# A three-stage graph network kernel: tile loads a round later, first groups' rows loaded ahead of the barriers

## Chip, cores and metric

One core of one Trainium2 chip (eight cores, one used). The metric is device time of the whole kernel in microseconds, median over runs.

## The reference

There are 50,000 nodes of 128 features, 12,500 random edges and one self loop per node, sorted by destination. Two graph convolutions with degree norms come first, then a message-passing layer; each block has a residual and a layer norm.

```python
# block 1, twice (W1,b1 then W2,b2)
hs   = h * norm_src[:, None]
agg  = segment_sum(hs[src_idx], dst_idx)
h    = relu(agg * norm_dst[:, None] @ W + b)
# after both: x = layernorm(x + h)
# block 2
edge_new = relu(concat([x[src], x[dst]]) @ We1 + be1) @ We2 + be2
agg      = segment_sum(edge_new, dst)
mesh_new = relu(concat([x, agg]) @ Wn1 + bn1) @ Wn2 + bn2
out      = layernorm(x + (x + mesh_new))
```

## The kernel before

**Groups and stages.** The nodes are cut into G = 98 groups of 512 (four node rows per partition, tiles of 128x4x128). A stage runs over all groups: stage 0 is the first convolution, stage 1 the second with its layer norm, stage 2 the message layer. A stage reads whole-graph tables in DRAM that the stage before wrote (`hs_tab`, then `x1_tab`; the profile prints both tables with names like `hs_tab` and `x_tab`), since an edge can point to any node. So there is a barrier between stages: `tables_complete` (L433) waits until every group's store of the last stage has landed, and every engine calls it.

**Self loops and edges.** Each group's own rows (its self loops) are loaded whole by SyncE (`load`, L800, tile `fx`). The few other edges come by indirect gathers from GpSimd (L917, tile `fr`) and are added by a product with one-hot matrices that VectorE makes (L1128 and L1165, `hot_set`).

**Stage 1, per group.** TensorE's `stage_a` transposes the group's rows (L1471), adds the edges (`sums`, L1457); ScalarE copies the result (L1311); `stage_b` multiplies by the weights (L1510 and L1512); ScalarE applies relu and norm (L1336); VectorE adds the residual (L1174), takes statistics (L1182, L1190); ScalarE takes the root (L1305), VectorE the reciprocal (L1154); both normalise (L1299, L1196); SyncE stores (L866). In `stage_a` before, TensorE waits for the one-hots, the rows and the gathers, and then transposes.

**Stage 2, per round.** Edge messages are computed in chunks of 128 edges, five groups ahead (`EDGES = 5`): `chunk_a` transposes the gathered rows (L1485), `chunk_b` multiplies (L1492 to L1494), ScalarE applies relu, VectorE splits the result into three bf16 parts (L1204 to L1208, `parted`), and SyncE stores the chunk into `msg_tab` (L853). The edges of a group do not start at a chunk's edge, so SyncE loads them again from `msg_tab` as two tiles at offsets read from a table (L822, L823; profile name `early<-msg_tab`); TensorE sums them by one-hots (L1457, bf16). A tile may reach into two later chunks (`AHEAD_CHUNKS = 2`). The self loops of the group go another way: `stage_a` transposes the rows (L1478), ScalarE copies (L1314), `stage_b` multiplies (L1517), ScalarE applies relu (L1374, `scaled`). Then VectorE adds both (L1242), TensorE does the node network (L1553, L1555, L1557, and L1545 after ScalarE's L1379), VectorE adds the residual and takes statistics (L1141 to L1149, `posted`), ScalarE normalises (L1299) and SyncE stores the output (L870).

**What sets the order.** Every engine runs its own hand-written software pipeline (`pipeline`, L394): `body(at)` is called for each round j, and `at(d)` is group j+d, or none outside 0 to 97. The first bodies and the last are written out, the ones between are a hardware loop of four bodies per turn. Engines are in order and meet only by semaphores. `after(eng, sem, at, back)` waits until the semaphore has counted group at.g - back; `landed` does so for DMAs. Buffers are four deep for DMA tiles, two deep for others.

In stage 2, TensorE's body j does `chunk_a(j+5)`, `stage_a(j+1)`, the sums of group j, the last product of j-1, `stage_b(j+1)`, `chunk_b(j+5)`, the first layer of the node network for j. VectorE's body j adds for j, makes the one-hots of j+2, takes the statistics of j-1 (these release `posted`), splits chunk j+5, inverts for j-2. SyncE's body j does, in this order:

 1. tile loads of group j-1: wait for the store of chunk j+1 (the first group waits for chunks 0 to 2), and until the tile's buffer is free (`rsum`)
 2. x rows and degree row of group j (L805, L848): wait for `posted` and `hid` of group j-4
 3. store of chunk j+2 (L853): waits for `parted`
 4. output store of group j-6 (L870): waits for `result`

The x rows of groups 0 to 3 are loaded before the pipeline, behind the barrier.

## Time and profile before

| | us |
|---|---|
| median of 3 runs (1416.49 to 1417.05) | 1416.55 |
| profiled execution | 1421.2 |
| its span | 1419.2 |

| engine | busy us | share of span |
|---|---|---|
| TensorE matmul | 1186.7 | 84% |
| VectorE | 1130.6 | 80% |
| ScalarE | 942.8 | 66% |
| GpSimd | 654.1 | 46% |

The page cuts the span into 40 slices of 35.5 us. Stage 0 ends near 451 us, stage 1 runs from there to 785, stage 2 to the end. GB/s moved in a slice: 205 to 216 in stage 0, 239 to 266 in stage 1 (mostly 264), 136 to 157 in stage 2 (mostly 155). VectorE shows 90% and more in every slice inside stage 1, TensorE in every slice of stage 2 but the first and the last.

How to read it: busy time is an average, and a matmul's end is modelled. What sets the end is read from waits, from the chain that ended last, and from the step from one round to the next of the same instruction.

### The profile page before, as it was taken

The numbers are of one execution on the slowest core, as the hardware profiler recorded it, in microseconds if no ns is written. First come the engines' busy times: TensorE is split into PE (matmuls) and PEld (weight loads), VectorE is DVE, ScalarE is ACT, GpSimd is POOL, SyncE is SP. The second block draws the span as 40 slices with busy tenths as digits, with TensorE's granted clock in tenths as the row PEclk, the third lists the DMA queues.
The fourth block names the chain that finished last, engine by engine and source line by source line (L and its number), as shares of the span: only waits on it lengthen the run. The fifth ranks groups of instructions, "written<-read, shape, count | busy, mean of one in ns | idle before, by whom it ended". The sixth has DMA issues, their size and how long they took to land.

```text
span 1419.2 us, 37296 instructions
## 1 busy us (share of the span) xinstructions
PE 1186.7 (84%) x7085; PEld 872.4 (61%) x7207; DVE 1130.6 (80%) x4520; ACT 942.8 (66%) x2684; POOL 654.1 (46%) x627
## 2 busy tenths in 40 slices
PE   1176999999997887777877599999999999999996
PEld 1142777777785766666666365666566666656663
DVE  6899888888885899999999377777777777777776
ACT  4202777777775777777778366766676666667666
POOL 3173777777301777767774532333333333323300
PEclk9987999999998999999999699999999999999999
DMA  1012677777765888888887445555555554555543
GB/s 37 12 24 73 171 212 210 211 216 214 205 188 162 244 264 265 264 260 264 266 263 239 123 136 157 151 152 155 154 153 154 157 150 152 156 156 149 156 141 114
DMA packets 190952, 245.79 MB, mean 173 GB/s; under 512 B 44075, under 2 KB 96705, under 8 KB 190904
## 3 DMA queue, kind: packets, MB, share of 16 engines
q1 hardware_dynamic: 169688, 218.95, 50.1%
q0 software_dynamic: 18816, 25.76, 7.8%
q10 hardware_dynamic: 2400, 0.59, 0.2%
q14 instruction: 36, 0.29, 0.1%
q8 instruction: 12, 0.20, 0.1%
HBM read 170.22 MB, written 87.77 MB: 182 GB/s over the span
## 4 chain that ended last, share of the span: by engine, by line
PE 26%; SPq 21%; DVE 18%; DMA 17%; issue 13%; ACT 4%; DVEq 0%; ACTq 0%; another core or an unknown queue 0%; POOL 0%; POOLq 0%
DMA msg_tab<-early 14%; PE pA L1457 8%; SPq L822 8%; SPq L823 6%; PE pB L1512 6%; PE pA L1471 5%; DVE fst L1182 3%; SPq L805 3%; SPq L848 2%; DVE fhot L1165 2%; DVE early L1174 2%; DVE early L1046 1%; ACT go L1299 1%; PE pC L1501 1%; DVE fmv L1190 1%
## 5 line engine op out<-in xcount | busy, mean ns | idle before, releaser
L917 POOL DMA_INDIRECT early<-in_x_dram,sidx x196 | 220.7, 1126 | 125.0 <-issue 91.6
L1512 PEld LDWEIGHTS pB<-w,aT 128*128 128x128 f32 x1568 | 205.9, 192 | 23.3
L1512 PE MATMUL pB<-w,aT 128*128 128x128 f32 x1568 | 206.6, 275 | 3.9
L917 POOL DMA_INDIRECT ga<-hs_tab,sidx x100 | 115.6, 1156 | 128.6 <-DMA hs_tab<-go 83.3
L1311 ACT COPY aT<-pA 128x512 f32<-128x512 f32 x196 | 114.9, 586 | 88.3 <-PE pA L1457 84.5
L1242 DVE TENSOR_TENSOR aT<-pC,early 128x512 f32<-128x512 f32 x98 | 67.8, 692 | 117.7 <-PE pC L1457 117.7
L917 POOL DMA_INDIRECT ga<-x_tab,dense_src x50 | 50.1, 1001 | 190.5 <-issue 168.1
L917 POOL DMA_INDIRECT late<-hs_tab,sidx x96 | 111.3, 1159 | 40.4 <-issue 40.4
L1299 ACT ACTIVATE go<-early,fnm,frs 128x128 f32<-128x128 f32 x300 | 125.8, 487 | 1.9 <-DVE fnm L1158 1.9
L1379 ACT ACTIVATE mT<-pC,bn1c 128x512 f32<-128x512 f32 x98 | 67.4, 688 | 87.7 <-PE pC L1557 44.1
L917 POOL DMA_INDIRECT late<-x_tab,dense_src x48 | 47.9, 998 | 167.8 <-issue 167.5
L1299 ACT ACTIVATE late<-early,fnm,frs 128x128 f32<-128x128 f32 x288 | 120.8, 487 | 0.7 <-DVE fnm L1158 0.6
L1336 ACT ACTIVATE z<-pB,ndst 128x128 f32<-128x128 f32 x392 | 110.2, 362 | 1.4 <-PE pB L1512 1.4
L1545 PE MATMUL pD<-wn,mT 128*128 128x128 f32 x784 | 103.8, 275 | 0.9 <-ACT mT L1379 0.8
L1517 PE MATMUL pB<-xT,wes 128*128 128x512 f32 x196 | 101.5, 600 | 0.9 <-ACT xT L1314 0.9
L1553 PE MATMUL pC<-xT,wn1a 128*128 128x512 f32 x196 | 100.3, 593 | 0.0
L1555 PE MATMUL pC<-aT,wf 128*128 128x512 f32 x196 | 100.1, 592 | 0.0
L1545 PEld LDWEIGHTS pD<-wn,mT 128*128 128x128 f32 x784 | 95.2, 192 | 3.0 <-ACT mT L1379 1.9
L1314 ACT COPY xT<-pA 128x512 f32<-128x512 f32 x98 | 57.4, 586 | 57.1 <-PE pA L1478 57.1
L1145 DVE BATCH_NORM_STATS2 fst<-early 128x6 f32<-128x128 f32 x392 | 85.5, 281 | 3.3
L1182 DVE BATCH_NORM_STATS2 fst<-early 128x6 f32<-128x128 f32 x392 | 84.6, 278 | 0.0
L1457 PE MATMUL pC<-early 128*128 128x256 bf16 x588 | 80.2, 273 | 0.1
(289 smaller groups left out, 3004.4 us busy)
## 6 DMA issues: line engine op xcount, KB each, us to landing
early<-in_x_dram SPq DMA_DIRECT2D x97, 256.0 KB
early<-msg_tab SPq DMA_DIRECT2D x196, 96.0 KB, 2.0
hs_tab<-go SPq DMA_DIRECT2D x50, 256.0 KB
gx<-hs_tab SPq DMA_DIRECT2D x50, 256.0 KB
x_tab<-go SPq DMA_DIRECT2D x50, 256.0 KB, 3.2
gx<-x_tab SPq DMA_DIRECT2D x50, 256.0 KB, 2.7
gx<-in_x_dram SPq DMA_DIRECT2D x49, 256.0 KB
out_dram<-go SPq DMA_DIRECT2D x49, 256.0 KB
```

The source lines that it names most:

```text
L822: first = sp.value_load(starts_i[0:1, bass.ds(g.g * 2 + h, 1)], min_val=0, max_val=EN)
L917: nc.gpsimd.indirect_dma_start(out=dest, out_offset=None, in_=(x, hs_tab, x1_tab)[s][:, :], in_offset=bass.IndirectOffsetOnAxis(ap=index, ...
L1182: last = nc.vector.bn_stats(fst[g.r][:, i, :], fy[g.r][:, i, :])
L1299: last = nc.scalar.activation(fo[g.r][:, i, :], fy[g.r][:, i, :], ACT.Identity, scale=frs[g.r][:, i:i + 1], bias=fnm[g.r][:, i:i + 1])
L1311: nc.scalar.copy(aT[g.b][:, :], pA[g.b][:, :]).then_inc(ph.evacuated, 1)
L1336: last = nc.scalar.activation((fo[g.r] if s == 0 else z[g.b])[:, i, :], pB[g.b][:, i * D:(i + 1) * D], ACT.Relu, scale=(nboth if s == 0 el ...
L1457: last = nc.tensor.matmul(halves(dest, h), rows[:, h, :], ones_of[:, h, :].rearrange("p (i q) -> p i q", i=B), start=first and h == 0, sto ...
L1512: last = nc.tensor.matmul(pB[g.b][:, i * P:(i + 1) * P], aT[g.b][:, i * P:(i + 1) * P], (w1 if s == 0 else w2)[:, :], start=False, stop=i ...
L1517: nc.tensor.matmul(pB[0][:, :], wes[:, :], xT[g.b][:, :], start=True, stop=True).then_inc(ph.mixed, 1)
L1545: last = nc.tensor.matmul(pD[g.b][:, i * P:(i + 1) * P], mT[g.b][:, i * P:(i + 1) * P], wn2[:, :], start=True, stop=True)
L1553: nc.tensor.matmul(pC[1][:, :], wn1a[:, :], xT[g.b][:, :], start=True, stop=False)
L1555: nc.tensor.matmul(pC[1][:, :], wf[:, :], aT[g.b][:, :], start=False, stop=False)
```

## The change

SyncE's tile loads of stage 2 move from group j-1 to group j-2 in body j; they wait for chunk j instead of chunk j+1. One semaphore increment is added there. SyncE's loads of the rows of groups 0 to 3 are issued in stage 1 and 2 before `tables_complete`, once the buffers are free and these groups' own rows have been stored; so are the first four root loads of stage 1 and degree rows of stage 2. The stores of the degree table and of the vector parts move behind these. ScalarE and TensorE compute the self loops of groups 0 and 1 of stage 2 (`stage_a`, `evacuate`, `stage_b`, `root_messages`) before their pipelines, TensorE without `tables_complete`, ScalarE with it behind them; `later` leaves these groups out of the pipeline. In stage 1, `stage_a` waits for one-hots and gathers only behind the transposes.

```diff
+        def later(g):
+            return g and not (isinstance(g.g, int) and g.g < 2)
...
# SyncE
                 ph = phases[s]
-                if s:
-                    tables_complete(sp, s - 1)
...
-                if s == 1:
-
-                    sp.wait_ge(f_deg16, 1)
-                    for c in range(4):
-                        m = min(P, G * B - c * P)
-                        sp.dma_start(deg16_tab[c * P:c * P + m, :], degT16[0:m, c, :]).then_inc(f_tabs, 16)
-
-                    sp.wait_ge(f_parts, 1)
-                    sp.dma_start(vpart_tab.rearrange("(o k) d -> o k d", o=1), vparts[:, :, :]).then_inc(f_parts_in, 16)
...
-                    if s == 2 and at(-1):
-                        g = at(-1)
-                        needed = [at(-1 + k) for k in range(AHEAD_CHUNKS + 1)] if isinstance(g.g, int) and g.g == 0 else [at(-1 + AHEAD_CHUNKS)]
+                    if s == 2 and at(-2):
+                        g = at(-2)
+                        needed = [at(-2 + k) for k in range(AHEAD_CHUNKS + 1)] if isinstance(g.g, int) and g.g == 0 else [at(-2 + AHEAD_CHUNKS)]
                         for c in needed:
                             if c:
                                 sp.wait_ge(ph.chunk_stored[c.r], 16 * c.u + 16)
+                        sp.sem_inc(held, 1)
                         after(sp, ph.rsum, g, 4)
                         sp.sem_inc(held, 1)
...
-                    if g and s == 2 and isinstance(g.g, int) and g.g < 4:
+                    if g and s and isinstance(g.g, int) and g.g < 4:
                         g = None
...
+                firsts = [At(k, k, 0) for k in range(4)]
+                if s:
+                    sp.wait_ge(phases[0].hot_set if s == 1 else phases[1].summed, G)
+                    for g in firsts:
+                        sp.wait_ge(phases[s - 1].stored[g.r], 16)
+                        load(g, fx, (x, hs_tab, x1_tab)[s], ph.x_in)
+                if s == 1:
+                    sp.wait_ge(phases[0].mixed, G)
+                    for g in firsts:
+                        sp.dma_start(fq[g.r][0:9 * B, :], root_tab.rearrange("(g i) k p -> g (i k) p", i=B)[bass.ds(g.g, 1)].rearrange("g q p -> (g q) p")).then_inc(ph.q_in[g.r], 16)
+                    sp.wait_ge(f_deg16, 1)
+                    for c in range(4):
+                        m = min(P, G * B - c * P)
+                        sp.dma_start(deg16_tab[c * P:c * P + m, :], degT16[0:m, c, :]).then_inc(f_tabs, 16)
+                    sp.wait_ge(f_parts, 1)
+                    sp.dma_start(vpart_tab.rearrange("(o k) d -> o k d", o=1), vparts[:, :, :]).then_inc(f_parts_in, 16)
                 if s == 2:
-                    for g in [At(k, k, 0) for k in range(4)]:
-                        load(g, fx, x1_tab, ph.x_in)
+                    for g in firsts:
                         sp.dma_start(fd[g.r][0:3, :], deg16_tab.rearrange("(g i) p -> g (i p)", i=B)[bass.ds(g.g, 1), :].to_broadcast([3, GN])).then_inc(ph.d_in[g.r], 16)
+                if s:
+                    tables_complete(sp, s - 1)
                 pipeline(sp, body, (3, 0, EDGES - 3)[s], lag, 2)
...
# ScalarE
-                if s:
+                if s == 1:
                     tables_complete(act, s - 1)
...
+                def root_messages(g, ph=ph):
+                    after(act, ph.mixed, g)
+                    after(act, ph.radd, g, 2)
+                    nc.scalar.activation(fs[g.b][:, :], pB[0][:, :], ACT.Relu, bias=be1c[:, 0:1]).then_inc(ph.scaled, 1)
...
-                    if at(1):
+                    if later(at(1)):
                         evacuate(at(1))
...
+                if s == 2:
+                    for g in (At(0, 0, 0), At(1, 1, 0)):
+                        evacuate(g)
+                    for g in (At(0, 0, 0), At(1, 1, 0)):
+                        root_messages(g)
+                    tables_complete(act, s - 1)
                 pipeline(act, body, (4, 2, EDGES)[s], (0, 2, 3)[s])
...
# TensorE
-                if s:
+                if s == 1:
                     tables_complete(pe, s - 1)
...
                 if s == 2:
                     pe.wait_ge(f_parts_in, 16 * 4)
+                    pe.wait_ge(phases[1].evacuated, G)
+                    pe.wait_ge(phases[1].scaled, G)
...
                     if s < 2:
-                        after(pe, ph.hot_set, g)
                         pe.wait_ge(ph.x_in[g.r], 16 * g.u + 16)
                         if s == 0:
+                            after(pe, ph.hot_set, g)
                             after(pe, ph.scaled_msg, g)
-                        else:
-                            landed(pe, ph.gathered, g, 2)
                         after(pe, ph.evacuated, g, 2)
                         for i in range(B):
                             nc.tensor.matmul(pA[g.b][:, i * P:(i + 1) * P], (v3(mT[g.b][:, :]) if s == 0 else fx[g.r])[:, i, :], ident[:, :],
                                              start=i == 0, stop=False, is_transpose=True, skip_group_check=True)
+                        if s == 1:
+                            after(pe, ph.hot_set, g)
+                            landed(pe, ph.gathered, g, 2)
...
+                if s == 2:
+                    for g in (At(0, 0, 0), At(1, 1, 0)):
+                        stage_a(g)
+                    for g in (At(0, 0, 0), At(1, 1, 0)):
+                        stage_b(g)
                 pipeline(pe, body, (5, 2, EDGES)[s], 1 if s == 2 else 0)
```

## Rows read from the trace of the kernel before

**Rows 1.** The page, part 4: the chain that ended last, shares by line.

```profile
DMA msg_tab<-early 14%; PE pA L1457 8%; SPq L822 8%; SPq L823 6%; PE pB L1512 6%; PE pA L1471 5%; DVE fst L1182 3%; SPq L805 3%; SPq L848 2%; DVE fhot L1165 2%; DVE early L1174 2%; DVE early L1046 1%; ACT go L1299 1%; PE pC L1501 1%; DVE fmv L1190 1%
```

**Rows 2.** Waits of SyncE's queue, 850 to 1400: for whom, total, times, longest.

```profile
SPq L820 <- DMA msg_tab<-early: 63.7, 66, 1.1
SPq L161 <- DMA msg_tab<-early: 13.5, 21, 0.7
```

**Rows 3.** Timeline of SyncE's queue, one round of stage 2: start us, us, what.

```profile
1008.63 0.37 SPq L853 DMA_DIRECT2D msg_tab<-early  x1
1009.27 0.35 SPq L870 DMA_DIRECT2D out_dram<-go  x1
1011.73 1.55 SPq L823 DMA_DIRECT2D early<-msg_tab  x2
1013.55 0.33 SPq L805 DMA_DIRECT2D late<-x_tab  x1
1014.08 0.30 SPq L848 DMA_DIRECT2D fd<-deg_tab  x1
1014.72 0.37 SPq L853 DMA_DIRECT2D msg_tab<-early  x1
```

**Rows 4.** Timeline of TensorE in stage 2; idle before and releaser in brackets.

```profile
830.49 0.38 PE L1485 MATMUL pA<-ident,ga 128*128 128x128 f32 x2
830.71 0.60 PE L1478 MATMUL pA<-ident,gx 128*128 128x128 f32 x4
...
841.85 0.66 PE L1478 MATMUL pA<-ident,late 128*128 128x128 f32 x4
...
854.89 0.65 PE L1478 MATMUL pA<-ident,gx 128*128 128x128 f32 x4 [0.80 <-DMA gx<-x_tab]
...
860.27 0.38 PE L1485 MATMUL pA<-ident,late 128*128 128x128 f32 x2
...
1388.17 0.66 PE L1478 MATMUL pA<-ident,late 128*128 128x128 f32 x4 [1.16 <-DMA late<-x_tab]
```

**Rows 5.** Stage 1, 480 to 770: waits, then VectorE's timeline, then the chain.

```profile
PE pA L1471 <- DVE fhot L1165: 45.6, 44, 1.2
...
DVE frs L1154 <- ACT fsd L1305: 12.7, 42, 0.5
...
482.52 0.68 DVE L1174 TENSOR_TENSOR early<-z,early 128x512 f32<-128x512 f32 x1
...
767.07 0.68 DVE L1174 TENSOR_TENSOR early<-z,early 128x512 f32<-128x512 f32 x1
...
706.39 0.63 PE pA L1471 x4
```

**Rows 6.** Timeline around the first barrier: gather of group 0, its sums.

```profile
455.72 1.00 POOL L917 DMA_INDIRECT ga<-hs_tab,sidx  x1 [0.30 <-issue]
...
461.21 1.91 PE L1457 MATMUL pA<-fhot,ga 128*128 128x256 f32 x4
```

**Rows 7.** DMA issues, 850 to 1400: KB each, median us from issue to landing.

```profile
early<-msg_tab SPq DMA_DIRECT2D x180, 96.0 KB, 2.0
...
late<-x_tab,dense_src POOLq DMA_INDIRECT x40, 2.7
```

**Rows 8.** Timeline around the second barrier: SyncE's queue and TensorE.

```profile
789.27 0.36 SPq L805 DMA_DIRECT2D gx<-x_tab  x1
...
794.31 0.66 PE L1485 MATMUL pA<-ident,ga 128*128 128x128 f32 x2 [16.07 <-DMA ga<-x_tab,dense_dst]
...
805.65 2.07 PE L1517 MATMUL pB<-xT,wes 128*128 128x512 f32 x2 [0.68 <-ACT xT L1314]
...
809.33 0.82 PE L1457 MATMUL pC<-early 128*128 128x256 bf16 x6
```

**Rows 9.** Timeline of one round in stage 2: sums, then VectorE's statistics.

```profile
1010.72 0.82 PE L1457 MATMUL pC<-early 128*128 128x256 bf16 x6
...
1015.14 0.38 DVE L1149 BATCH_NORM_AGGREGATE fmv<-fst 128x2 f32<-128x6 f32 x4 [0.16 <-DVE fst L1145]
```

## Prediction of the changed kernel's time

> **What bounds the kernel now.** I read first the shares of the chain of work that ended last: no line holds more than 14%, and the largest is the landing of a store into the message table, with SyncE's two tile-load lines at 8% and 6% behind it [rows 1]. Then SyncE's own waits inside stage 2: in 88 rounds it waited 63.7 + 13.5 = 77.2 us for that store, 0.88 us a round [rows 2]. Then one round of SyncE's queue [rows 3]: the chunk store goes out at 1008.63, the output store at 1009.27, the two tile loads start at 1011.73, the x load follows at 1013.55, the degree load at 1014.08, the next chunk store at 1014.72. So each round holds one whole landing, because the tile of a group waits for a chunk that SyncE stored a round earlier. Last, TensorE against that [rows 4]: 88 rounds from 841.85 to 1388.17 take 6.21 us each, while its work is shorter. In the unrolled start it steps from its chunk transposes to the next self-loop transposes in 0.22 us (830.49 to 830.71); in the loop it gets from self-loop transposes to chunk transposes in 5.38 us (854.89 to 860.27); together 5.60 us. Stage 2 is bound by SyncE, by 0.61 us a round.
>
> Stage 1 is another thing. A group takes (767.07 - 482.52)/87 = 3.27 us, TensorE's transposes of a group stand 45.6 us in all behind VectorE's one-hots, and VectorE itself waits 12.7 us for ScalarE's square root in 42 places [rows 5]. That is a ring over two groups: one-hots, transposes (0.63 us), sums, ScalarE's copy, normalisation and root, VectorE's reciprocal and the rest of its body, one-hots again. VectorE has almost no other idle time.
>
> **The change, part by part.** The sum is made on the profiled execution (span 1419.2 us, 1421.2 us in all). The median of the runs is 1416.55 us, 4.65 us less, and I take the difference off unchanged.
>
> *First gap.* SyncE now issues the four x loads right behind the last output stores instead of behind the message parts, then four root loads, then the four degree stores and the vector parts, which are past the barrier now. Nobody waits for the two tables in this stage; TensorE still waits until VectorE has made the parts, as before. TensorE transposes group 0 before the one-hots and the gathers are there. Its sums then wait for the second gather, issued at 455.72; gathers land 2.7 us after issue, so 458.4 instead of the 461.21 of before [rows 6, 7]. That is 2.8 us at group 0. Later groups are paced by GpSimd and then by VectorE, so I keep 2.0 us (0 to 2.8).
>
> *Stage 1, the order on TensorE.* The diff also moves the wait for one-hots and gathers behind the transposes, in every group. The 0.63 us of transposes leave the ring, about 0.1 us of weight load comes in: (6.54 - 0.53)/2 = 3.01 us a group. VectorE's own pace without its wait for the root is 3.27 - 12.7/87 = 3.12 us, and it decides. The gain is 0.14 us in some 93 groups, 13 us. Bounds: nothing, if something else ends last, and 0.26 x 93 = 24 us by the ring alone. Transposes need only x rows, loaded some 6 us ahead, and a free bank.
>
> *Second gap.* x rows of groups 0 to 3 go out directly behind the last output stores, about 1.5 us before their 789.27, then the degree rows. TensorE and ScalarE work off the self loops of groups 0 and 1 before the first chunk. They stand ahead of that chunk in both in-order queues. Price with the slow clock: two sets of transposes at 1.1 us (twice the 0.60 of the fast one), two products at 2.07 us, two hand-overs to ScalarE at 0.7 us = 7.7 us from about 790.4 on (789.27 - 1.5 + 2.7 for the landing), so the chunk that began at 794.31 begins at 798.1, 3.8 us later [rows 4, 8]. What comes back: of before, two rounds lose this work: in the first at the slow clock (the product that starts at 805.65, its transposes and the 0.68 us of waiting between them), in the second 1.3 us at the fast clock. The tile of group 0 is loaded a step later too, but chunk 2 has landed by then. If the clock stays low I get 2.5 us lost, if it rises early in the gap 1.5 us gained (the chunks are then paced by the gathers, as before). I take 0.5 us lost. The first products of before show the low level, and the sums at 809.33 (0.82 us for six) the high one [rows 8]. The Trainium skill ("TensorE: Matmul & The Clock Gate", Part 1: The HAM clock gate) has the clock follow how busy the array has been; by that rule the work put into the gap would buy the early rise, and the sum would be 2 us better.
>
> *Tile loads one round later.* The landing goes out of SyncE's round: its own work is 6.21 - 0.88 = 5.33 us, plus about 0.06 for the added semaphore increment, 5.39, less than TensorE's 5.60. But the slack of the tile shrinks from three rounds to two. In SyncE's body j the loads of tile j-2 stand behind body j-1, and that one holds the x load j-1, which waits for the norm statistics of group j-5. VectorE computes these in its body j-4, behind TensorE's sums of group j-4. TensorE needs tile j-2 two rounds after those sums. The path:
>  - sums start (1010.72) to statistics done (1015.14 + 0.38): 4.80 us, in line with the other rounds [rows 9]
>  - two hand-overs between engines, 0.4 us together, an estimate (VectorE's row shows 0.16 for one inside the engine)
>  - x load to chunk store 1.17 us; chunk store to output store 0.64 us [rows 3]
>  - output store to first tile load 2.46 us, less the 0.88 us of waiting, plus 0.06: 1.64 us
>  - first to end of second tile load 1.55, so second start 1.20 us after the first
>  - landing 2.0 us [rows 7]
>
> Sum 11.85 us for two rounds, 5.93 us a round. Above 5.60, so this path decides, and the gain is (6.21 - 5.93) x 88 = 24.5 us. The other candidate, split parts to chunk store, is shorter: the store is reached over the x load anyway. Bounds: 53.5 us if the path is at most 11.2 us and TensorE decides, and below nothing if the path is over 12.4 us. In the last rounds, which have no chunk work, SyncE held TensorE up by 1.16 us as late as 1388.17 [rows 4]; 2 us come back there.
>
> Sum: -2.0 - 13 + 0.5 - 24.5 - 2.0 = -41 us. 1416.55 - 41 = **1375.5 us**, a profiled span of some 1378 us.
>
> **The rivals.**
>  - *TensorE decides in stage 2.* If statistics or landing come 0.3 us a hand-over sooner, the path is under 11.2 us and rounds fall to 5.60. For: my path is only 0.65 us too long, with two estimated hand-overs; the unrolled rounds did run at TensorE's pace. Against: every row in the path is a median. -2 - 13 + 0.5 - 53.5 - 2 = -70: 1346.5 us. The Trainium skill ("DMA: Bandwidth & Descriptors", Rules for kernel authors) says to issue early and wait late, so that the fixed cost of a transfer overlaps. By that rule the whole landing would hide here, which is this rival.
>  - *Stage 1 gives nothing,* because its DMA or ScalarE ends last once the transposes are gone. GpSimd's gathers and three 256 KB transfers per group make 264 GB/s there against some 155 in stage 2 (both in the table of the page's slices). Then 1388.5 us.
>  - *The landing wait was only cover:* the round stays over 6.1 us since SyncE meets the statistics as late as it met the landing. Path 12.2 us or more, gain 10 us or less there, 1390 to 1400 us.
>  - *Slower.* The tile loads now follow the 256 KB output store at 1.64 instead of 2.46 us, while that takes 2 us to land. If they share its engines until it is done, their landing grows. From a path of 12.42 us on stage 2 loses, and from 12.75 us (0.9 us more than I count) it eats the 16.5 us of the other parts. With 1.2 us more the round is 6.53 us, +28 us: 1428 us. Against it: only the first tile load overlaps, the second starts 2.84 us after the store.
>
> **How the numbers follow.** Forecast 0.45; TensorE decides 0.25; stage 1 nothing 0.14; landing only cover 0.10; slower 0.04; 0.02 for an exact cancelling. The forecast's own range is 1366 to 1386. The range for all is 1344 to 1400: it reaches the TensorE case with its second gap, and the two weaker ones. A measurement of this kernel can tell 0.2% (2.8 us) from no change. Faster by more than that 0.94, within it 0.02, slower 0.04.
>
> **What would show it.** Stage 2: TensorE's idle time moved from the self-loop transposes (waiting for x) to the sums (waiting for the message table), rounds of 5.93 us, SyncE waiting for VectorE's statistics and no longer for a store. At 5.60 us with no such idle time the first rival holds. Stage 1: groups of 3.12 us and VectorE without waits for the root; 3.27 us would end that step. First gap: sums near 458.4. Second gap: the first chunk later than before by up to 3.8 us relative to the last store. The forecast is wrong in its core if the path of the tile is not 11.85 us; each 0.1 us in it is worth 4.4 us.

## The result, and the profile after

The changed kernel takes **1396.74 us** (median of 4 runs, 1396.16 to 1398.19). The kernel before took 1416.52 us beside it (4 runs, 1416.38 to 1417.05). The ratio is 0.9862 with a 95% interval of 0.9846 to 0.9877, so the change saves 19.8 us, where the forecast was 41 us. The time lies inside the range for all cases and outside the forecast's own range. The direction held, and so did the mechanism in stage 1 and in the loop of stage 2; the sizes of both were off, and what was to come back in the second gap and in the last rounds did not come. The rest of this document is about the missing half.

The page of the changed kernel: its span, the slices of TensorE and its clock, and the chain that ended last (part 4). The chain's line is to be held against [rows 1].

```profile
span 1394.2 us, 37319 instructions
...
PE   1176999999998888888886699999999999999996
...
PEclk9997999999999899999999599999999999999998
...
PE pB L1531 6%; PE pA L1475 6%; DVE fst L1191 5%; PE pC L1475 4%; PE pD L1564 4%; PE pB L1536 4%; PE pC L1572 3%; PE pC L1574 3%; DVE early L1183 3%; DMA early<-msg_tab 3%; PE pA L1487 3%; SPq L814 2%; DVE fmv L1199 2%; PE pA L1497 2%; DVE fhot L1174 2%
```

The landing of the chunk store (14% before) has left the chain. New in it is the landing of the tile load (`early<-msg_tab`, 3%). SyncE's two tile-load lines, 8% and 6% before, are down to 2% (L814, the read of the tile's offset), and by engine TensorE's share rose from 26% to 46% and VectorE's from 18% to 30%. Lines have moved: L815 is the tile load (L823 before), L796 the x load (L805), L840 the degree load (L848), L845 the chunk store (L853), L862 the output store (L870), L1475 the sums (L1457), L1158 the norm statistics (L1149), L1504 and L1497 the transposes of chunk and self loop (L1485, L1478).

Waits in stage 2 of the changed kernel, 830 to 1370 (engine, line, for whom: us in total, times, longest), to be held against [rows 2, 4]:

```profile
PE pC L1475 <- issue: 22.7, 24, 1.3
PEld pC L1475 <- DMA early<-msg_tab: 20.2, 21, 1.3
PE pC L1475 <- DMA early<-msg_tab: 15.3, 21, 1.0
SPq L828 <- DVE fmv L1158: 41.4, 45, 2.3
```

SyncE no longer waits for any store. It waits for VectorE's statistics in every second round, and TensorE waits at the sums for the message table. The rows of PE and PEld (TensorE's weight load) are the same 21 stops seen twice, so they are not added. The 24 stops that the profile puts down to "issue" fall into the rounds between: at 998.73, for instance, after 0.97 us of idle time, the sums start 1.99 us behind the second tile load (996.74), about as far behind it as at 1010.86, where the landing is named (1.96 us). With them TensorE stood still for 38.0 us at the sums, in 45 of some 88 rounds. Waits of stage 1, 480 to 760, against [rows 5]:

```profile
PEld pA L1475 <- DVE late L1174: 28.7, 45, 0.8
...
PE pA L1475 <- DVE fhot L1174: 18.3, 45, 0.4
PE pA L1475 <- DVE late L1174: 18.0, 45, 0.6
...
DVE frs L1163 <- ACT fsd L1314: 0.3, 1, 0.3
```

TensorE waits for the one-hots at the sums now and no longer ahead of the transposes. VectorE's wait for the root is 0.3 us in one place, from 12.7 us in 42.

**Where the time went.** The table gives, from the timelines of the profiled executions, the time between landmarks: first transpose of the gap ahead of stage 1 (of the weights, L1429 before and L1446 after) to the first residual of stage 1 (gap 1); first to last residual (stage 1, 97 steps); last residual to the first chunk's transposes and to the second group's sums (gap 2); 88 rounds of the stage-2 loop; and the span. The kernels from the third line on are experiments, told below.

| kernel | gap 1 | stage 1 | first chunk | gap 2 to sums | 88 rounds | one round | span |
|---|---|---|---|---|---|---|---|
| before | 15.71 | 314.74 | 12.25 | 32.42 | 546.33 | 6.21 | 1419.2 |
| after | 15.46 | 296.54 | 15.81 | 37.45 | 536.07 | 6.09 | 1394.2 |
| before, second profile | 16.34 | 314.79 | 12.32 | 32.46 | 543.92 | 6.18 | 1418.3 |
| after, second profile | 15.35 | 296.39 | 15.70 | 37.25 | 537.53 | 6.11 | 1396.0 |
| order alone | 16.01 | 296.57 | 12.32 | 32.66 | 542.53 | 6.17 | 1397.8 |
| tile loads alone | 15.62 | 314.73 | 12.73 | 32.07 | 536.19 | 6.09 | 1410.9 |
| gap edits alone | 15.19 | 314.78 | 14.96 | 32.60 | 542.72 | 6.17 | 1416.2 |
| no self loops in gap 2 | 14.86 | 296.57 | 11.60 | 32.89 | 537.50 | 6.11 | 1391.7 |
| fixed tile offset | 15.34 | 296.82 | 15.91 | 36.37 | 490.25 | 5.57 | 1347.3 |
| store first | 14.77 | 297.36 | 15.68 | 35.76 | 487.84 | 5.54 | 1346.2 |
| store first, again | 15.12 | 297.56 | 15.77 | 36.12 | 487.84 | 5.54 | 1344.3 |
| before, store first | 17.16 | 314.87 | 12.55 | 32.49 | 487.85 | 5.54 | 1361.7 |
| store first, tile late | 14.05 | 296.92 | 14.88 | 33.05 | 561.44 | 6.38 | 1417.1 |
| store first, no self loops | 15.25 | 296.49 | 12.07 | 33.08 | 487.84 | 5.54 | 1341.5 |

From before to after, by spans: gap 1 -0.3, stage 1 -18.2, gap 2 +5.0, the loop -10.3, and about -1.4 in the start, which the change doesn't touch; the few unrolled rounds gave +0.3 and the tail -0.3. That is -25.0 us between the profiled executions. The medians show 19.8 us, because the profiled execution of before was 4.65 us over its median and that of after 0.6 us under its own.

### The profile page after: what moved, and what is told of

Read it like the earlier page. It is cut to its first block, busy times and chain, and to the rows that moved or that the text cites. A ratio compares the mean times of both kernels' runs of the same rounds, so it can differ in the third digit from the quotient of the medians.

```text
span 1394.2 us, 37319 instructions
## 1 busy us (share of the span) xinstructions
PE 1188.0 (85%) x7085; PEld 873.0 (63%) x7207; DVE 1125.0 (81%) x4520; ACT 939.9 (67%) x2684; POOL 654.3 (47%) x627
## 4 chain that ended last, share of the span: by engine, by line
PE 46%; DVE 30%; issue 11%; SPq 6%; DMA 4%; ACT 1%; DVEq 1%; POOL 0%; another core or an unknown queue 0%; ACTq 0%; POOLq 0%
PE pB L1531 6%; PE pA L1475 6%; DVE fst L1191 5%; PE pC L1475 4%; PE pD L1564 4%; PE pB L1536 4%; PE pC L1572 3%; PE pC L1574 3%; DVE early L1183 3%; DMA early<-msg_tab 3%; PE pA L1487 3%; SPq L814 2%; DVE fmv L1199 2%; PE pA L1497 2%; DVE fhot L1174 2%
## 5 line engine op out<-in xcount | busy, mean ns | idle before, releaser
L926 POOL DMA_INDIRECT early<-in_x_dram,sidx x196 | 223.6, 1141 | 125.0 <-issue 93.2
L1531 PEld LDWEIGHTS pB<-w,aT 128*128 128x128 f32 x1568 | 206.6, 192 | 23.5 <-issue 0.3
L926 POOL DMA_INDIRECT late<-hs_tab,sidx x96 | 107.3, 1117 | 38.8 <-issue 38.8
L1475 PE MATMUL pC<-early 128*128 128x256 bf16 x588 | 80.9, 274 | 42.9 <-issue 23.5
L1382 ACT ACTIVATE fm<-pB 128x128 f32<-128x128 f32 x98 | 27.2, 278 | 101.5 <-PE pB L1513 101.5
L1475 PEld LDWEIGHTS pC<-early 128*128 128x128 bf16 x588 | 51.7, 97 | 63.1 <-issue 36.1
L1154 DVE BATCH_NORM_STATS2 fst<-early 128x6 f32<-128x128 f32 x392 | 85.5, 281 | 3.3
```

Of the source, the lines that this page charges most:

```text
L926: nc.gpsimd.indirect_dma_start(out=dest, out_offset=None, in_=(x, hs_tab, x1_tab)[s][:, :], in_offset=bass.IndirectOffsetOnAxis(ap=index, ...
L1154: last = nc.vector.bn_stats(fst[g.r][:, i, :], fy[g.r][:, i, :])
L1475: last = nc.tensor.matmul(halves(dest, h), rows[:, h, :], ones_of[:, h, :].rearrange("p (i q) -> p i q", i=B), start=first and h == 0, sto ...
L1531: last = nc.tensor.matmul(pB[g.b][:, i * P:(i + 1) * P], aT[g.b][:, i * P:(i + 1) * P], (w1 if s == 0 else w2)[:, :], start=False, stop=i ...
```

## The experiments

The first four ran on one chip, beside a kernel before of 1419.77 us; the next four on another, beside 1421.07 us; the last four on a third, beside 1419.02 us.

**1. The order on TensorE alone**, put into the kernel before:

```diff
                     if s < 2:
-                        after(pe, ph.hot_set, g)
                         pe.wait_ge(ph.x_in[g.r], 16 * g.u + 16)
                         if s == 0:
+                            after(pe, ph.hot_set, g)
                             after(pe, ph.scaled_msg, g)
-                        else:
-                            landed(pe, ph.gathered, g, 2)
...
+                        if s == 1:
+                            after(pe, ph.hot_set, g)
+                            landed(pe, ph.gathered, g, 2)
                         sums(pA[g.b], ...)
```

> The kernel before with the order of TensorE's waits in stage 1 alone (transposes ahead of one-hots and gathers). Theory, stage 1 was a ring through the 0.63 us of transposes: groups go from 3.27 to about 3.08 us as in the changed kernel, 18 us less (1398.5 us). Rival, the gain of stage 1 came from the rows loaded ahead at the barrier: then 3.27 us stays and the time is within 2 us of 1416.5.

Measured: 1401.99 us, ratio 0.9869 (0.9847 to 0.9891), 17.8 us less. Stage 1 falls from 314.74 to 296.57 us, which is what the whole change does to it. The move of two waits behind four transposes carries this gain by itself.

**2. The tile loads a round later alone**, in the kernel before:

```diff
-                    if s == 2 and at(-1):
-                        g = at(-1)
-                        needed = [at(-1 + k) ...] ... else [at(-1 + AHEAD_CHUNKS)]
+                    if s == 2 and at(-2):
+                        g = at(-2)
+                        needed = [at(-2 + k) ...] ... else [at(-2 + AHEAD_CHUNKS)]
...
+                        sp.sem_inc(held, 1)
                         after(sp, ph.rsum, g, 4)
```

> The kernel before with the tile loads one round later alone. Theory, the round of stage 2 is half the tile's path of 12.2 us: rounds of 6.08 to 6.11 us in place of 6.21, 10 to 12 us less (1405 us). Rival, the loss of slack is paid for by the other parts of the change: then rounds near 5.93 us, 24 us less (1392 us).

Measured: 1412.6 us, ratio 0.9937 (0.9914 to 0.9961), 7.2 us less, where 10 to 12 us were expected. The round is 6.09 us, as the theory had it, but it comes down from 6.17 or 6.18 us (experiments 1, 3 and 4, same chip) and not from 6.21. Its waits in stage 2, 830 to 1370, are those of the changed kernel:

```profile
SPq L837 <- DVE fmv L1150: 44.9, 46, 1.8
...
PEld pC L1458 <- DMA early<-msg_tab: 20.6, 21, 1.3
PE pC L1458 <- DMA early<-msg_tab: 15.6, 21, 1.0
```

So the short gain in the loop belongs to this edit, and not to its meeting with the others.

**3. The edits around both barriers alone** (x loads ahead, self loops of two groups in the second gap), in the kernel before; the diff is that of the change without the two above.

> The kernel before with both gap edits (rows ahead of the barriers, two groups' self loops in the second gap) alone. Theory, the self loops delay the first chunk by 3.6 us and nothing of that comes back since stage 2 is paced by the landing of the chunk stores, while the first gap gives under 1 us: 1 to 5 us slower, 1417.5 to 1421.5 us. Rival, the gaps are a gain of a few us as meant: 1412 to 1415 us.

Measured: 1421.29 us, ratio 1.0008 (0.9996 to 1.002): no difference. The three parts add up: -17.8, -7.2 and +1.5 make -23.5, and the whole change took 22.6 us off in experiment 5. But the gap itself came out otherwise than in the changed kernel: the second group's sums start 32.60 us behind the last residual, not 37.45. That is one execution, and the fastest of this kernel's ten (1418.22 us; the others reach 1423.38), so the gap of a typical one may be longer. Experiments 5, 7, 11 and 12 bear on that.

**4. The kernel before, a second profile.**

> The kernel before itself, once more with a profile. Theory, the 4.65 us by which its profiled execution lay over its median belongs to that one execution: then its span in this profile is 1414 to 1415 us. Rival, the profiled execution is always that much longer: 1419 us again.

Measured: 1420.19 us with a span of 1418.3 us, where the median of the 13 runs was 1419.77 us. Its loop took 543.92 us, 6.18 us a round. By its bare number the rival came out, but this chip's median is some 3 us above the 1416.52 us of the result, and over its own median the profiled execution lies only 0.4 us. The excess of 4.65 us in the profiled execution of before was therefore its own, and some 2.4 us of it sat in the very loop from which the prediction read 6.21 us a round.

**5. The changed kernel, a second profile.**

> The changed kernel itself again, with a profile, for comparison within one chip. Theory on the second gap: TensorE's clock there is not fixed by the program, since the profiled execution of the changed kernel stayed at the low level up to the first sums while the kernel with the gap edits alone rose 4 us into its self loops: then this execution may show either, with the first sums 27.5 to 29.5 us (high) or 31 us (low) after stage 1's last residual sum. Rival, the clock follows the program: 31.2 us again.

Measured: 1398.52 us, ratio 0.9842 (0.9817 to 0.9868), and the second gap at 37.25 us again, with the first sums 31.0 us behind the last residual. Here the rival's figure came out. What decides between the two is the pair of experiments 7 and 12, one kernel in two profiles.

**6. The changed kernel without the self loops in the second gap** (the loads stay ahead):

```diff
         def later(g):
-            return g and not (isinstance(g.g, int) and g.g < 2)
+            return g
...
-                    for g in (At(0, 0, 0), At(1, 1, 0)):
-                        stage_a(g)
-                    for g in (At(0, 0, 0), At(1, 1, 0)):
-                        stage_b(g)
```

with the two loops of ScalarE that go with them.

> The changed kernel without the two groups' self loops in the second gap; rows are still loaded ahead and the tile loads are late. Theory, the self loops only delay the first chunk: it starts 12.3 us after stage 1's last residual sum again (15.8 in the changed kernel) and 2 to 5 us are gained. Rival, what they take out of the first rounds pays for the delay: the same time or up to 2 us slower.

Measured: 1394.59 us, ratio 0.9817 (0.9791 to 0.9842), 3.9 us under experiment 5. The first chunk starts 11.60 us behind the last residual, 4.2 us sooner than in the changed kernel and 0.65 us sooner than before, and the sums of the second group 4.6 us sooner. The loads ahead are worth 0.65 us; the self loops cost all that they take.

**7. Store first.** The changed kernel with its tile loads put back where they were, and the chunk store moved from behind the x and degree loads to a place right behind the tile loads (the added semaphore increment goes, too):

```diff
-                    if s == 2 and at(-2):
-                        g = at(-2)
+                    if s == 2 and at(-1):
+                        g = at(-1)
...
+                    if s == 2 and at(EDGES - 3):
+                        c = at(EDGES - 3)
+                        after(sp, ph.parted, c)
+                        sp.sem_inc(held, 1)
+                        sp.dma_start(msg_tab[...], chunk_parts[c.r]...)
                     g = at(0)
                     if g and s and isinstance(g.g, int) and g.g < 4:
                         g = None
...
-                    if s == 2 and at(EDGES - 3):
-                        ...
```

> The changed kernel with another order in SyncE's round of stage 2: tile loads of group j-1 again (three rounds of slack), and the chunk store moved directly behind them, ahead of x load, degree load and output store, so that these cover its landing. Theory, the round is the longest of tile path, SyncE's own work and TensorE: the path has a round of slack more, no landing stands in the queue, SyncE's own work is 5.3 to 5.7 us: rounds of 5.6 to 5.75 us, 30 to 40 us less than the changed kernel. Rival, the traffic of the DMA engines or VectorE sets the 6.08 us: no change.

Measured: 1346.9 us, ratio 0.9476 (0.9449 to 0.9502), 51.6 us under the changed kernel. The round is 5.54 us. Engine time from 850 to 1300 (per engine: busy us and instructions for PE, PEld, DVE, ACT, POOL; then granted clock, DMA share, GB/s), first the changed kernel, then this one:

```profile
850.00:1300.00 450.00, 416.28 (x2329) 277.40 (x2365) 337.55 (x1329) 314.52 (x812) 147.94 (x148) 1.00 0.51 156
```

```profile
850.00:1300.00 450.00, 450.00 (x2594) 307.36 (x2593) 369.93 (x1460) 345.38 (x892) 157.45 (x158) 1.00 0.57 171
```

TensorE is busy for all of the 450 us. The kernel is at TensorE's own pace, which the prediction had put at 5.60 us.

In its second gap the granted clock is 0.50 until 786, 0.79 in the next microsecond and 1.00 from 787 on, 12 us behind the first transposes (774.15). The same kernel in experiment 12 stays at 0.50 until 798.

**8. Fixed tile offset.** The changed kernel in which SyncE doesn't read the tile's offset; it always loads the tile at the group's number, so the choice of edges is left out:

```diff
-                            first = sp.value_load(starts_i[0:1, bass.ds(g.g * 2 + h, 1)], min_val=0, max_val=EN)
-                            sp.dma_start(tile_parts[g.r][:, h, :, :]..., msg_tab[bass.ds(first, P), :])
+                            sp.dma_start(tile_parts[g.r][:, h, :, :]..., msg_tab[bass.ds(g.g * P, P), :])
```

> The changed kernel with a fixed offset for both tile loads of a group (row 128g of the message table) in place of the offsets that SyncE reads; it leaves out the choice of the right edges. Theory, the two reads are some 1.8 us of the 12.16 us of the tile's path: the path falls to some 10.5 us, TensorE decides, rounds of 5.60 us, 42 us less than the changed kernel. Rival, the path is not what sets the round: rounds stay at 6.08 us or fall by less than 0.2 us.

Measured: 1349.36 us in one run (its results differ, since other edges are summed), rounds of 5.57 us, no wait of TensorE for the message table. SyncE waits in nearly every round and has time to spare, 830 to 1300:

```profile
SPq L827 <- DVE fmv L1157: 153.1, 84, 2.7
```

The two reads of a round and the register operations that go with them are enough to lift the tile's path over TensorE's pace. The second tile load now starts 0.5 us behind the first, where it was 1.20.

**9. The kernel before with the chunk store first**, and nothing of the change:

> The kernel before with one edit: the chunk store stands right behind the tile loads in SyncE's order instead of behind the node and degree loads; the tile loads stay where they were. Theory (the landing of the chunk store held the round only because it was issued late, and moving the tile loads a round later was never needed): the stage-2 round falls from 6.2 to about 5.55 us, as in the changed kernel with the same edit, so about 88 x 0.65 = 55 us less than before, some 1365 us beside 1420. Rival (the edit pays only together with the loads ahead or the new first rounds): the round stays above 5.8 us and the time above 1385 us.

Measured: 1362.54 us, ratio 0.9596 (0.958 to 0.9612), 56.5 us less. Its round is 5.54 us and its chain of stage 2 is TensorE's; SyncE's waits from 850 to 1330 are for the split parts alone:

```profile
SPq L827 <- DVE early L1208: 13.5, 28, 0.7
```

Five lines of code in another place do two and a half times what the whole change does (22.6 us in experiment 5), with the tile loads where they always were. SyncE's timeline, one round:

```profile
1000.43 0.36 SPq L828 DMA_DIRECT2D msg_tab<-early  x1
1001.13 0.34 SPq L805 DMA_DIRECT2D gx<-x_tab  x1
1001.66 0.30 SPq L853 DMA_DIRECT2D fd<-deg_tab  x1
1002.31 0.36 SPq L870 DMA_DIRECT2D out_dram<-late  x1
1003.79 1.50 SPq L823 DMA_DIRECT2D early<-msg_tab  x2
```

The store (L828 here) now has three other issues between it and the wait for its landing, where before it had the output store alone [rows 3]. The landing never was too long for the round; the store went out late.

**10. Store first, without the self loops in the gap** (experiments 6 and 7 together):

> The changed kernel with the chunk store right behind the tile loads (tile loads where they were before) and without the two groups' self loops in the second gap. Theory (the self loops cost 4.4 us there, whatever the rounds behind them do): about 4 us less than the same kernel with the self loops, 1343 us beside its 1347. Rival (with the faster rounds the two self loops done early are worth having): the same time or more, 1347 to 1351 us.

Measured: 1343.32 us, ratio 0.9463 (0.9447 to 0.9479), 2.5 us under the same kernel with the self loops (experiment 12). The sign is the theory's, its size a little smaller. This is the best version found: a ratio to the kernel before of 0.9463, where the changed kernel has 0.9862 (0.9842 in experiment 5).

**11. Store first with the tile loads a round late.** The changed kernel with the chunk store moved and the tile loads left at `at(-2)`:

> The changed kernel with its tile loads a round late as they are, and only the chunk store moved right behind them. Theory (the round of the changed kernel is half of the path from the sums over SyncE's queue to the late tile load, 12.16 us, and the chunk store's 0.65 us is a term of it): the path falls to 11.5 us and the round to 5.75 us, so about 29 us less than the changed kernel, 1369 us beside its 1398. Rivals: the chunk store's landing now ends the round in some way and it stays at 6.0 us or more (1393 us or more); or TensorE decides at once, with 5.55 us (1352 us).

Measured: 1422.44 us, ratio 1.0029 (1.0017 to 1.0041), 6.38 us a round. The theory had 5.75 us. The first rival has the right side by its number (6.0 us or more) and the wrong cause: SyncE waits for no landing. The mechanism is seen in SyncE's waits, 850 to 1350, and in the chain (start us, us, what):

```profile
SPq L819 <- DVE early L1217: 75.3, 57, 2.6
```

```profile
1010.31 0.15 DVE fmv L1158
...
1011.16 0.30 DVE early L1217
1011.70 0.36 SPq L820
1012.34 0.34 SPq L796
1012.86 0.30 SPq L845
1013.47 0.37 SPq L862
...
1014.23 0.45 SPq L814
...
1015.13 0.34 SPq L815
...
1016.31 1.81 DMA early<-msg_tab
1018.16 0.83 PE pC L1475 x6
```

The chunk store waits for VectorE's split of the edges (L1217), which ends at 1011.46, while the statistics on which the x load waits are done at 1010.69. I had taken its 0.65 us out of the path; in truth it only changed places inside it, and brought a wait along that ends 0.77 us later. The path shown takes 12.27 us for two rounds, others up to 13.2, and the mean is 12.76. A late tile load stands behind all four other DMAs in either order. What frees experiment 7 is that the tile loads stand a whole round ahead of the x load that waits for VectorE.

**12. Store first, again,** as the yardstick for 9 to 11:

> The changed kernel with the chunk store right behind the tile loads and the tile loads where they were before, once more, as the yardstick on this chip for the three kernels beside it: 1347 us, round 5.54 us in every theory.

Measured: 1345.81 us, ratio 0.9481 (0.9465 to 0.9497).

## Why the forecast was twice too large

The tile path, the step that failed. The mechanism is the one that the prediction named: TensorE's idle time moved from the self-loop transposes to the sums, SyncE waits for VectorE's statistics, and no store ends a round. Its length was wrong: 12.16 us for two rounds and not 11.85. The chain of the changed kernel over one such path (start us, us, what):

```profile
1003.31 0.23 DVE fmv L1158 x2
...
1003.79 0.33 SPq L796
1004.30 0.30 SPq L840
...
1004.95 0.37 SPq L845
...
1005.65 0.35 SPq L862
...
1006.40 0.83 SPq L814
...
1007.69 0.36 SPq L815
...
1008.19 0.27 SPq L814
...
1008.90 1.92 DMA early<-msg_tab
1010.86 0.83 PE pC L1475 x6
```

Term by term, means over the loop beside the prediction's values:

| term | forecast | measured |
|---|---|---|
| sums start to statistics | 4.80 | 4.80 |
| hand-over(s) | 0.40 | 0.40 (to the x load) |
| x load to chunk store | 1.17 | 1.17 |
| chunk store to output store | 0.64 | 0.66 |
| output store to first tile load | 1.64 | 1.98 |
| first to second tile load | 1.20 | 1.20 |
| landing, to the sums | 2.0 | 1.95 |
| sum | 11.85 | 12.16 |

The hand-over of 0.40 is a mean over all rounds. In the 43 of 85 rounds in which TensorE did wait it is 0.25 us, and the stretch from output store to first tile load is 2.09 us, so there the error of that one stretch is larger still.

The mis-sized term is "output store to first tile load 2.46 us, less the 0.88 us of waiting, plus 0.06: 1.64 us". It measured 1.98 us (1.51 to 2.25). In the chain it is 1007.69 - 1005.65 = 2.04 us, and the read of the offset, one word into a register of SyncE's, fills 0.83 of them. All reads of that line in stage 2, minimum/median/maximum in ns, first in the changed kernel, then (L822) in the kernel before:

```profile
L814 SPq TENSOR_LOAD <-starts_i x165: 263/276/840, 849.9 to 1349.5; - x165
```

```profile
L822 SPq TENSOR_LOAD <-starts_i x161: 264/272/447, 850.2 to 1347.2; - x161
```

Half of these are the second read of a round, 0.27 us in both. The first read of a round took 0.43 to 0.45 us in every one of 80 rounds before. In the changed kernel it took 0.71 us in the mean (82 rounds, 0.43 to 0.84), which is 0.27 of the 0.34 us that are missing. Taking the wait out of the term was right; that the read behind it would stay as it was, was not. What lengthens it stays open. It starts 0.46 us behind the end of the output store's issue in the mean, against 1.2 us before, but in experiments 9 and 11 it starts 0.36 and 0.45 us behind it and takes 0.53 and 0.55 us. In every fourth round, where SyncE's loop turns, it starts 0.80 us behind; that read is the short one in the changed kernel (0.54 us, the others 0.76) and the long one in experiment 11 (0.76, the others 0.48). So the distance alone is not the cause, and no run separated it further. That the reads decide between a bound by this path and one by TensorE is shown by experiment 8.

The size of the error, by the prediction's own rate (4.4 us for 0.1 us of path): 0.31 x 44 = 13.6 us. The forecast of the loop was -24.5, the measured -10.3.

The reference round. The prediction read 6.21 us a round off an execution that was 4.65 us over its median, and took these 4.65 us off the result "unchanged". The second profile of before has 6.18 us, and experiments 1 and 3, whose stage 2 is that of before, 6.17 us. The excess was in good part in the loop, so it was counted twice: once as time that the change would save, once as an offset. That is 2.4 to 3.8 us of the 21 us that are missing.

The floor. "TensorE decides" was forecast at 5.60 us a round; experiments 7, 8, 9 and 10 show 5.54 to 5.57. The Trainium skill ("DMA: Bandwidth & Descriptors", Rules for kernel authors) has it that a transfer is to be issued early and waited for late, so that its fixed cost overlaps. In the changed kernel the store's landing did hide, but the tile load, issued a round later and behind everything else, lost its own cover: TensorE stood still for 38.0 us at the sums, of which the profile names the tile load for 15.3. The rule is borne out by experiment 9, which issues the store earlier and nothing later: 56.5 us.

Stage 1. The mechanism was right and the size too small: 3.08 us a group against a forecast of 3.12, which gives 18.2 us and not 13. VectorE between 490 and 750 (third entry: its busy us), first before, then after:

```profile
490.00:750.00 260.00, 205.99 (x1313) 176.57 (x1354) 240.86 (x1193) 204.22 (x636) 186.47 (x161) 1.00 0.86 264
```

```profile
490.00:750.00 260.00, 223.20 (x1391) 186.87 (x1433) 251.70 (x1268) 217.56 (x677) 195.16 (x170) 1.00 0.89 281
```

At 3.27 and 3.08 us a group these are 79.5 and 84.4 groups, so VectorE's idle time fell from 0.24 to 0.10 us a group, the 0.14 us forecast, and its busy time from 3.03 to 2.98 us, which was not. Why that fell, no run shows. The rival that this part gives nothing fell in experiment 1.

First gap. "Sums near 458.4" held: they start at 457.96, 3.2 us sooner in absolute time and 1.9 us sooner behind the first transposes of the gap. But of the 2.0 us that I kept, 0.25 us reached the first residual (1.0 us between the second profiles of both kernels). Of the 1.6 us that were lost on the way, 0.75 us are in the second group's sums (1.91 us at 460.65, where before they took 1.16) and 0.6 us in the eight products behind them (1.64 us, before 1.05). All of these ran at the slow clock in the changed kernel, windows 460 to 466 (granted clock is the third number from the end):

```profile
460.00:462.00 2.00, 2.00 (x9) 1.73 (x8) 0.64 (x2) 0.59 (x1) 1.59 (x2) 0.50 0.44 144
...
464.00:466.00 2.00, 1.95 (x15) 1.78 (x14) 0.30 (x1) 1.38 (x5) 1.50 (x2) 1.00 0.18 32
```

The level is 1.2 GHz until about 464, and the products behind the early sums run at it (eight in 1.64 us at 462.79).

Second gap. The price of the self loops was well read: the first chunk starts 3.56 us later behind the last residual, against 3.8. What was wrong is "what comes back". Nothing did: at the second group's sums the delay is 5.0 us, where I had 0.5. TensorE in the gap of the changed kernel (idle before and its releaser in brackets), and three windows of the same stretch:

```profile
770.70 1.09 PE L1497 MATMUL pA<-ident,gx 128*128 128x128 f32 x4 [12.28 <-DMA gx<-x_tab]
...
776.22 2.04 PE L1536 MATMUL pB<-xT,wes 128*128 128x512 f32 x2 [0.87 <-ACT early L1338]
778.05 0.63 PE L1504 MATMUL pA<-ident,ga 128*128 128x128 f32 x2
...
793.41 1.44 PE L1475 MATMUL pC<-early 128*128 128x256 bf16 x6 [3.87 <-DMA early<-msg_tab]
```

```profile
790.00:792.00 2.00, 0.00 (x0) 0.00 (x0) 0.47 (x2) 0.00 (x0) 1.61 (x2) 0.50 0.36 105
...
796.00:798.00 2.00, 2.00 (x3) 0.72 (x3) 0.81 (x3) 0.40 (x2) 0.00 (x0) 0.50 0.02 6
798.00:800.00 2.00, 1.95 (x11) 1.22 (x11) 0.00 (x0) 0.77 (x2) 0.00 (x0) 0.87 0.29 90
```

The clock stays at 1.2 GHz until 798, all six chunks are made at it, TensorE then idles 3.87 us for tile 0, whose load goes out at 790.09, and the first sums take 1.44 us where before they took 0.82 [rows 8]. The gap edits alone (experiment 3) run the same self loops in the gap, but their second product is fast and the chunks with it:

```profile
795.40 1.10 PE L1534 MATMUL pB<-xT,wes 128*128 128x512 f32 x2 [0.87 <-ACT early L1337]
796.34 0.38 PE L1502 MATMUL pA<-ident,ga 128*128 128x128 f32 x2
```

There the second group's sums start 32.60 us behind the last residual, 0.2 us later than before, so the 0.5 us of loss were a fair price for a gap with an early rise. Experiment 11, whose gap holds the same instructions on TensorE as the changed kernel, was at 2.4 GHz from about 777 to 787 and needed 33.05 us. In both, the clock was back at 1.2 GHz at the first sums, which took 1.44 us there too. Both are the fastest of their kernel's ten executions. The forecast put itself between 2.5 us lost without the rise and 1.5 us gained with it; without it, 5.0 us were lost.

The Trainium skill ("TensorE: Matmul & The Clock Gate", Part 1: The HAM clock gate) ties the clock to how busy the array has been. From that the prediction had that the work in the gap would buy the early rise and the sum be 2 us better. The rise came in experiments 3 and 11, without a net gain, and halfway through the chunks in experiment 7; in both profiles of the changed kernel, in experiment 8 and in experiment 12, which is experiment 7's kernel again, the clock stayed at 1.2 GHz until about 798 for all the work in the gap.

Last rounds. The "2 us come back there" did not come: the tail is 30.27 us against 30.53.

Sum by the prediction's terms, forecast and measured: first gap -2.0 and -0.3; stage 1 -13 and -18.2; second gap +0.5 and +5.0 (+5.3 with the unrolled rounds); loop -24.5 and -10.3; last rounds -2.0 and -0.3. The loop's 14 us and the second gap's 4.5 us were lost, and stage 1 gave 5 us back. The chances: what came is nearest to the case that the landing was only cover, which had 0.10 (a path of 12.2 us or more, 10 us or less of gain in the loop, 1390 to 1400 us). The two profiles have 12.16 and 12.22 us, the gain in the loop was 10.3 us against the first profile of before and 6.4 us between the second ones, and the time is 1396.74 us. The forecast's own case had 0.45. That the time also stands inside this case's 1390 to 1400 us is in part luck: the 5 us more of stage 1 and the 4.5 us lost in the second gap nearly cancel.

Two of the prediction's side sums do not close. Two hand-overs sooner by 0.3 us each leave 11.25 us, not quite the 11.2 us at which TensorE decides, and the 16.5 us of the other parts are used up at a path of 12.8 us, not 12.75. Neither touches the forecast.

## What to carry to other kernels

When a queue waits for a landing of its own, first look at what stands between the store's issue and that wait: moving the store ahead of independent issues on the same queue took 56.5 us off, where moving the waiting load back a round took 7.2 us off, since a load that is moved back lands behind every other wait of its queue and loses slack at the far end. A step that was read behind a wait need not keep its length when the wait goes (0.44 us became 0.71), so where a path of many steps comes out near another bound, its range has to reach over that bound. And what an execution took over the median sits somewhere, perhaps in the loop that is being costed: it can't be taken off unchanged at the end.

## What the runs showed of the hardware

- The first read of a one-word offset by SyncE in a round took 0.43 to 0.45 us in all rounds before, and 0.43 to 0.84 us (0.71 in the mean) in the changed kernel. What sets it was not found.
- The granted clock in the second gap is not fixed by the program. One and the same kernel, in experiments 7 and 12, rose to 2.4 GHz 12 us after the first transposes of the gap in the one (774.15 to 786) and 26 us after them in the other (771.83 to 798). The two ran on two chips. With the same instructions on TensorE it rose 28 us after them (770.70 to 798.5) in the changed kernel, and 5 us after them (771.52 to 777) in experiment 11. Between these two lie 4.4 us at the second group's sums (37.45 and 33.05).
- The same DMAs in a round, in four orders, gave rounds of 6.18 us (before), 6.09 (tile loads late), 5.54 (store first) and 6.38 (both).
